# Three Sinkhorn chains (tiles 0 and 1, tile 2, tile 3) in place of two, with the mixing in three parts

**Profile.** How to read it: one execution, slowest core, us unless ns; L and a number is a source line. 1 busy time by engine, 2 the same in 40 slices (tenths; PEclk the granted TensorE clock), 3 DMA queues, 4 the chain that set the end, 5 groups by cost and what they waited for, 6 DMA issues and landing times.

```text
span 293.5 us, 3714 instructions; the slowest of 8 cores (285.0 to 293.5 us)
## 1 busy us (share of the span) xinstructions
PE 278.9 (95%) x1273; PEld 216.0 (74%) x1273; DVE 160.5 (55%) x733; ACT 106.5 (36%) x188; POOL 39.0 (13%) x48
## 2 busy tenths in 40 slices
PE   7189999999999999999999999999999999989995
PEld 7178888888788888888888788887898855445372
DVE  0145696235333018215009301687999999998855
ACT  2045666073241055223037413074546603314210
POOL 2711321211211121121120000000000000004000
PEclk9759999999999999999999999999999999999999
DMA  2799993232252223223212000000892990002407
GB/s 72 202 317 347 318 302 123 80 137 71 71 145 71 71 87 132 71 80 124 84 71 71 0 2 0 0 2 1 337 326 56 219 207 8 0 0 92 195 23 265
DMA packets 9570, 35.10 MB, mean 120 GB/s; under 512 B 1616, under 2 KB 1744, under 8 KB 8400
## 3 DMA queue, kind: packets, MB, share of 16 engines
q1 hardware_dynamic: 4944, 18.09, 20.3%
q0 software_dynamic: 4608, 16.78, 17.5%
HBM read 26.47 MB, written 4.19 MB: 104 GB/s over the span
## 4 chain that ended last, share of the span: by engine, by line
PE 68%; DVE 24%; DMA 5%; issue 1%; ACT 1%; DVEq 0%
PE acc L883 56%; PE acc L1078 5%; DVE vec L755 4%; DVE work L757 4%; DVE vec L753 4%; DVE work L751 4%; DVE vec L749 4%; DVE vec L747 3%; DMA w_raw<-wt,row_of 3%; DMA ids_sb<-ids 2%; PE acc L1052 2%; PE acc L1057 1%; PE logit_ps L922 1%; PE logit_ps L919 1%; PE turn_ps L900 1%
## 5 line engine op out<-in xcount | busy, mean ns | idle before, releaser
L613 DVE TENSOR_TENSOR w_lo<-w_raw,w_hi 128x1024 fp32r<-128x1024 f32 x32 | 38.5, 1221 | 56.6 <-ACT w_hi L356 49.9
L883 PE MATMUL acc<-x_hi,w_hi 128*128 128x512 f32 x176 | 68.6, 390 | 0.0
L883 PE MATMUL acc<-x_hi,w_lo 128*128 128x512 f32 x176 | 68.5, 389 | 0.0
L883 PE MATMUL acc<-x_lo,w_hi 128*128 128x512 f32 x176 | 68.5, 389 | 0.0
L312 POOL DMA_INDIRECT w_raw<-wt,row_of x32 | 34.9, 1091 | 117.7 <-PE acc L883 98.7
L883 PEld LDWEIGHTS acc<-x_hi,w_hi 128*128 128x128 f32 x176 | 33.0, 188 | 7.7
L883 PEld LDWEIGHTS acc<-x_lo,w_hi 128*128 128x128 f32 x176 | 33.0, 188 | 7.0
L883 PEld LDWEIGHTS acc<-x_hi,w_lo 128*128 128x128 f32 x176 | 33.0, 188 | 7.0
L356 ACT ACTIVATE w_hi<-w_raw 128x1024 fp32r<-128x1024 f32 x31 | 31.8, 1048 | 3.5 <-DMA w_raw<-wt,row_of 3.5
L883 PE MATMUL acc<-w_hi,x_hi 128*128 128x512 f32 x64 | 25.6, 399 | 0.0
L883 PE MATMUL acc<-w_hi,x_lo 128*128 128x512 f32 x64 | 25.0, 390 | 0.0
(11 more groups left out here) (162 smaller groups left out, 356.2 us busy)
## 6 DMA issues: line engine op xcount, KB each, us to landing
x_raw<-xt SPq DMA_DIRECT2D x8, 512.0 KB, 10.9
planes<-xr SPq DMA_DIRECT2D x4, 1024.0 KB, 9.8
grouped<-cond_rows SPq DMA_DIRECT2D x12, 256.0 KB, 5.8
out<-planes SPq DMA_DIRECT2D x4, 512.0 KB, 2.7
out<-planes SPq DMA_DIRECT2D x8, 256.0 KB, 2.1
wb_raw<-wb SPq DMA_DIRECT2D x1, 1024.0 KB, 16.4
grouped<-cond_last SPq DMA_DIRECT2D x4, 256.0 KB, 14.4
w_raw<-wt,row_of POOLq DMA_INDIRECT x32, 4.2
```

What stands on the lines that cost most here:

```text
L613: tt(w_lo[:, slot, :, :], w_raw[:, slot, :].rearrange("p (k c) -> p k c", k=UNIT_CHUNKS), w_hi[:, slot, :, :].bitcast(F32), ALU.subtract). ...
L883: mm = nc.tensor.matmul(acc[part][:], halves[a][:, cut], whole[b], start=(chunk == 0 and m == 0), stop=(chunk == CHUNKS - 1 and m == 2))
```

**Old kernel.**

| what | before |
|---|---|
| median of the timed runs | 295.22 us |
| the profiled execution's own time | 295.47 us |
| span of its slowest core | 293.5 us |
| spans of the 8 cores | 285.0 to 293.5 us |
| VectorE busy in that span | 160.5 us (55%) |
| TensorE busy (matmuls) | 278.9 us (95%) |
| ScalarE busy | 106.5 us (36%) |
| GpSimd busy | 39.0 us (13%) |
| chain that ended last, by engine | PE 68%, DVE 24%, DMA 5%, issue 1%, ACT 1% |

**Task.**

```python
def sinkhorn_log(logits, num_iters=50, tau=0.1):
    Z = logits / tau
    ...
    def step(carry, _):
        u, v = carry
        u = -logsumexp(Z + v[..., None, :], axis=-1)
        v = -logsumexp(Z + u[..., :, None], axis=-2)
        return ((u, v), None)
    ...
    return jnp.exp(Z + u[..., :, None] + v[..., None, :])

# x: (8, 512, 2048); c = the product of x with the adapter matrix of its sequence
x_norm = c * rsqrt(mean(c * c, axis=-1, keepdims=True) + RMS_EPS)
H_res_logits = (x_norm @ W_res.T).reshape(B, T, 4, 4) + H_res_base
H_pre = softmax(x_norm @ W_pre.T + H_pre_base)
H_post = softmax(x_norm @ W_post.T + H_post_base)
H_res = (1.0 - g) * I + g * sinkhorn_log(H_res_logits)        # g = sigmoid(gate)
streams = c.reshape(B, T, 4, 512)
y = einsum('btnc,btn->btc', streams, H_pre) @ W_branch
x_mixed = einsum('btij,btjc->btic', H_res, streams)
return x + (x_mixed + einsum('btc,btn->btnc', y, H_post)).reshape(B, T, 2048)
```

**Patch.** The four tiles go into three groups: tiles 0 and 1, tile 2, tile 3. Each group has its own chain of 313 steps, its own softmax heads and its own small tiles. VectorE runs 38 steps of chain 0 alone, then 48 rounds of one step of chain 1 and one of chain 0, and then rounds that take a step of chain 2, one of chain 1 and one of chain 0, as long as each has steps left. The mixing has three parts to match: GpSimd builds the block matrices of groups 0 and 1 as each chain ends (12 planes, copied out by ScalarE), and VectorE builds those of tile 3 and adds the base to its 4 planes. On TensorE, tile 2 is projected inside the last pass. ScalarE's order has the answers of the new chain between its other work.

```diff
 TAU = 0.1
 
 
-GROUPS = 2
-GROUP_TILES = TILES // GROUPS
+GROUP_TILES = ((0, 1), (2,), (3,))
+GROUPS = len(GROUP_TILES)
+GROUP_OF = [(g, m) for g, tiles in enumerate(GROUP_TILES) for m in range(len(tiles))]
+EARLY_TILES = TILES - len(GROUP_TILES[-1])
 FIRST_ITERATIONS, SECOND_ITERATIONS = 25, 25
 
 
 QUARTERS, QUARTER = 4, P // 4
 PLANES = TILES * QUARTERS
-GROUP_PLANES = PLANES // GROUPS
-KEPT = 2
-ADDED = GROUP_PLANES + KEPT
+FIRST_PLANES = len(GROUP_TILES[0]) * QUARTERS
+ADDED = EARLY_TILES * QUARTERS
 
 
 
@@ -60,13 +61,13 @@
 LAST_SPLIT = {LAST * PASS_UNITS + 4: (8,), LAST * PASS_UNITS + 5: (9,), UNITS - 1: (10, 11)}
 LAST_PROJECT = {5: 8, 6: 9, 8: 10, 10: 11}
 GATHER_STEP = 13
-TURN_TILE, PROJECT_TILE = {10: 0, 16: 1, 24: 2}, {14: 0, 18: 1}
+TURN_TILE, PROJECT_TILE = {10: 0, 16: 1, 24: 2}, {14: 0, 18: 1, 25: 2}
 CONSTANTS_AT = 6
 BY_PRODUCT = 2
-WARM_BLOCKS, WARM_STEPS, WARM_END = 18, 8, 12
+WARM_BLOCKS, WARM_STEPS, WARM_END = 18, 4, 12
 WARM_UP = 33
 
-ALONE_STEPS = 81
+ALONE_STEPS, PAIR_STEPS = 38, 48
 
 
 A, B, LOG_A, LOG_B, ROWMAX, COLMAX = range(6)
...
             whole = [P, quarters.stop - quarters.start, STREAMS, QUARTER]
-            weights = own[:, quarters, m * STREAMS:(m + 1) * STREAMS]
-            return tt(block[:, m, quarters, :].rearrange("p q (i k) -> p q i k", i=STREAMS),
+            weights = own_kern[g][:, quarters, m * STREAMS:(m + 1) * STREAMS]
+            return tt(mix_block[:, t, quarters, :].rearrange("p q (i k) -> p q i k", i=STREAMS),
                       weights.unsqueeze(3).to_broadcast(whole),
                       same_token[:].unsqueeze(1).unsqueeze(1).to_broadcast(whole), ALU.mult)
+
+        def token_logits(t):
+
+            bank = gather_ps if t < len(GROUP_TILES[0]) else logit_ps
+            at_column = (t if t < len(GROUP_TILES[0]) else t - len(GROUP_TILES[0])) * NLOGIT
+            return bank[:, at_column:at_column + NLOGIT]
+
+        def spread_at(g, quarter):
+
+            start = GROUP_TILES[g][0] * QUARTERS * NRES + quarter * size[g] * NRES
+            return start, start + size[g] * NRES
+
+        def spread_of(g):
+            start, stop = spread_at(g, 0)[0], spread_at(g, QUARTERS - 1)[1]
+            return logit_ps[:, start:stop].rearrange("p (q f j) -> p q f j", q=QUARTERS, j=STREAMS)
...
-            for n in range(0, GROUP_PLANES, 2):
-                sp.wait_ge(first_out, n + 2)
+            for n in range(0, ADDED, 2):
+                sp.wait_ge(copied_out, n + 2)
                 sp.dma_start(out[n // 2, :, :].rearrange("p (e c) -> p e c", c=C),
                              planes[:, n:n + 2, :]).then_inc(stored, 16)
-            for n in range(GROUP_PLANES, PLANES):
-                if n < ADDED:
-                    sp.wait_ge(kept_out, n - GROUP_PLANES + 1)
-                else:
-                    sp.wait_ge(added_out, n + 1 - ADDED)
+            for n in range(ADDED, PLANES):
+                sp.wait_ge(added_out, n + 1 - ADDED)
                 sp.dma_start(out[n // 2, :, n % 2 * C:(n % 2 + 1) * C], planes[:, n, :]
                              ).then_inc(stored, 16)
-            sp.wait_ge(stored, (GROUP_PLANES // 2 + GROUP_PLANES) * 16)
+            sp.wait_ge(stored, (ADDED // 2 + PLANES - ADDED) * 16)
...
+            for g in range(GROUPS - 1):
+                pool.wait_ge(spread_copied, g + 1)
+                spread, pairs = spread_kern[g], pair_kern[g]
+                tt(spread[:], spread[:], same_stream[:].unsqueeze(1).unsqueeze(1)
+                   .to_broadcast([P, QUARTERS, size[g] * STREAMS, STREAMS]), ALU.mult
+                   ).then_inc(own_step[g], 1)
+                pool.wait_ge(own_step[g], 1)
+                tt(pairs[:], spread[:, :, :, 0:2], spread[:, :, :, 2:4], ALU.add
+                   ).then_inc(own_step[g], 1)
+                pool.wait_ge(own_step[g], 2)
+                tt(own_kern[g][:].unsqueeze(3), pairs[:, :, :, 0:1], pairs[:, :, :, 1:2],
+                   ALU.add).then_inc(own_step[g], 1)
+                pool.wait_ge(own_step[g], 3)
+                for t in GROUP_TILES[g]:
+                    for q in range(0, QUARTERS, 2):
+                        block_of(tt, t, slice(q, q + 2)).then_inc(mix_block_ready, 1)
...
-            def copy_spread():
-                act.wait_ge(kern_spread, 1)
-                width = QUARTERS * GROUP_TILES * NRES
-                nc.scalar.activation(first_spread[:], logit_ps[:, 0:width].rearrange(
-                    "p (q f j) -> p q f j", q=QUARTERS, j=STREAMS), ACT.Copy
-                    ).then_inc(spread_copied, 1)
-
-            def copy_first_out(n):
+            def copy_spread(g):
+                act.wait_ge(kern_spread, g + 1)
+                nc.scalar.activation(spread_kern[g][:], spread_of(g), ACT.Copy
+                                     ).then_inc(spread_copied, 1)
+
+            def copy_out(n):
                 act.wait_ge(mixed, n + 1)
                 nc.scalar.activation(planes[:, n, :], mix_bank[n % len(mix_bank)][:], ACT.Copy
-                                     ).then_inc(first_out, 1)
-
-            def copy_kept_out(n):
-                act.wait_ge(mixed, n + 1)
-                nc.scalar.activation(planes[:, n, :], mix_bank[n % len(mix_bank)][:], ACT.Copy
-                                     ).then_inc(kept_out, 1)
+                                     ).then_inc(copied_out, 1)
 
             for u in range(PASS_UNITS):
                 x_high(u)
...
@@ -550,16 +556,19 @@
             answer_heads(0)
             evacuate_last(2)
             copy_last_turned(2)
+            answer_rms(1)
             spread_pre(0)
+            answer_kernel(1)
             spread_pre(1)
+            answer_heads(1)
             spread_post(0)
             spread_post(1)
             evacuate_last(3)
             copy_last_turned(3)
-            answer_rms(1)
-            answer_kernel(1)
+            answer_rms(2)
+            answer_kernel(2)
             copy_rows(0)
-            answer_heads(1)
+            answer_heads(2)
             copy_rows(1)
             pre_high(0)
             pre_high(1)
@@ -585,21 +594,25 @@
             pre_low(3)
             copy_y(2)
             copy_y(3)
+            answer_row_logs(2)
+            answer_column_logs(2)
+            answer_anew(2)
             for n in range(ADDED, PLANES):
                 copy_base(n)
-            copy_spread()
-            for n in range(GROUP_PLANES):
-                copy_first_out(n)
-            for n in range(GROUP_PLANES, ADDED):
-                copy_kept_out(n)
+            copy_spread(0)
+            for n in range(FIRST_PLANES):
+                copy_out(n)
+            copy_spread(1)
+            for n in range(FIRST_PLANES, ADDED):
+                copy_out(n)
 
         @block.vector
         def _(dve):
             tt, reduce = nc.vector.tensor_tensor, nc.vector.tensor_reduce
             scalars, stt = nc.vector.tensor_scalar, nc.vector.scalar_tensor_tensor
-            heads_done = [0, 0]
-            done = [0, 0]
-            asked = [0, 0]
+            heads_done = [0] * GROUPS
+            done = [0] * GROUPS
+            asked = [0] * GROUPS
 
...
@@ -803,26 +816,24 @@
                 ins.then_inc(head_step[g], 1)
                 heads_done[g] += 1
 
-            def second_blocks():
+            def last_blocks():
 
                 dve.wait_ge(rows_turned, JOBS)
                 dve.wait_ge(kern_spread, GROUPS)
                 dve.wait_ge(masks_ready, 3)
-                width = QUARTERS * GROUP_TILES * NRES
-                tt(spread_kern[:], logit_ps[:, width:2 * width].rearrange(
-                    "p (q f j) -> p q f j", q=QUARTERS, j=STREAMS),
+                last = GROUPS - 1
+                tt(spread_kern[last][:], spread_of(last),
                    same_stream[:].unsqueeze(1).unsqueeze(1).to_broadcast(
-                       [P, QUARTERS, GROUP_TILES * STREAMS, STREAMS]), ALU.mult
-                   ).then_inc(own_step, 1)
-                dve.wait_ge(own_step, 1)
-                reduce(own_kern[:], spread_kern[:], AX, ALU.add).then_inc(own_step, 1)
-                dve.wait_ge(own_step, 2)
+                       [P, QUARTERS, size[last] * STREAMS, STREAMS]), ALU.mult
+                   ).then_inc(own_step[last], 1)
+                dve.wait_ge(own_step[last], 1)
+                reduce(own_kern[last][:], spread_kern[last][:], AX, ALU.add
+                       ).then_inc(own_step[last], 1)
+                dve.wait_ge(own_step[last], 2)
                 dve.wait_ge(acc_done, STREAMS * TILES)
-
-                for m in range(GROUP_TILES):
+                for t in GROUP_TILES[last]:
                     for q in range(0, QUARTERS, 2):
-                        block_of(tt, late_block, m, own_kern, slice(q, q + 2)
-                                 ).then_inc(late_block_ready, 1)
+                        block_of(tt, t, slice(q, q + 2)).then_inc(late_block_ready, 1)
 
             def add_base(n):
```

(161 more changed lines are left out.)

28 lines of the change are left out of this document (6 added, 22 removed).

**After the run.** New time over old: 1.0507, so slower.

The changed kernel takes 309.74 us (median; 308.88 to 311.06), against 295.04 us for the kernel before: a ratio of 1.0507, 95% interval 1.0481 to 1.0533. It is slower by 5%, beyond the upper end of the forecast range (302 us).

A forecast was written before the change was run, and what follows sets the result against it. VectorE's Sinkhorn chains were taken to bound the last 90 us, the end being the last chain's 313 steps plus its tail. Terms -3.6 + 4.5 - 1.7 + 1.3 + 0.5 = +1.0 us gave 296.2 us, between 291.5 and 302.

The forecast's parts named there:

- chains 4.6 us longer: VectorE's chains: longer triple rounds +4.5 us, shorter last rounds -1.7, later last-chain start +1.3, extra waits and GpSimd round +0.5.
- the strongest rival: VectorE: three instructions take 0.28 to 0.30 us every triple round, chain ends 11 us later before savings; slower chance 0.12.
- the sum: Whole kernel: -3.6 + 4.5 - 1.7 + 1.3 + 0.5 = +1.0 us, no change within 2%, chance 0.81.
- The tail term of -3.6 us: Behind the last chain: 4 planes mixed instead of 8 at 0.86 us each save 3.4 us, smaller blocks perhaps 0.2.
- Rounds of three on VectorE: Third instruction in about 227 last-chain rounds: 0.252 us a round against 0.232, +4.5 us, +0 to +11 possible.
- 4.5 + 0.5 = 5.0 us: VectorE: +4.5 us for rounds of three, +0.5 us for extra log waits and another GpSimd block round beside it.
- -1.7 us: VectorE's last 86 rounds: only small instructions, 0.17 against 0.19 us for 16 against 32 elements, saving 1.7 us.
- The start of the last chain: After tile 2's squares at 193.6 us, 48 rounds with ScalarE answers: start at 206 us against some 204.8, +1.3 us.

**Why the prediction was wrong.**

The prediction took the last chain and a shorter tail for the whole path: chains 4.6 us longer, tail 3.6 us shorter, 296 us in all, with 303 us as the strongest rival, should VectorE's rounds of three be slow. The change took 309.74 us against 295.04, and the main cause is one that the sum had no term for: **the work that TensorE has between the end of chain 0 and the spreading of the last chain's matrices, 31.4 us on the slowest core, is longer than the 18.6 us between the ends of chain 0 and chain 2.** TensorE takes its work in a fixed order, so chain 2's matrices, ready at 285.7 us, were spread from 298.5 us, 12.8 us late.

**The step that failed: that four planes behind the last chain cost half of eight, with TensorE standing ready.** The tail term of -3.6 us was right for the tail alone: from the start of the last spreading to the end of the span the kernel before took 12.6 us and the changed one 9.2 us. It held only if TensorE was free when the last chain ended; that wait was put at nothing, and it is 12.8 us. Before, TensorE had finished its queue 2.6 us ahead of the last chain's end; that was all the slack there was. (TensorE's busy time in the last 60 us of before is not largely filler: filler transposes are 5.6 us of 54.9 us.) The change put into this queue:

- the bases of two more planes (3.4 us; matmul pairs at 0.86 us, two a plane), which before were summed ahead of chain 0's end;
- the four mixes of tile 2 (3.4 us at full clock), which before lay behind the end of the last chain;
- a second spreading with ScalarE's copy and GpSimd's blocks in series, 3.0 us from 289.84 to 292.79 us, behind the bases though chain 1 had ended at 275.7 us;
- two stretches at half clock: TensorE had nothing to do for 5.8 us ahead of chain 0's end and for 2.0 us during GpSimd's blocks, and behind each the granted clock was 0.5 (1.2 GHz, the lower of its two levels). The spreading of chain 0 took 1.92 us instead of 0.97, 18 fillers 4.10 us instead of 2.19, and single matmuls of the mixes up to 1.22 us instead of 0.59 us.

It also shortened the time that the queue has: chain 0 ended 19.8 us ahead of the last chain before and 18.6 us after. The Trainium skill says in "TensorE: Matmul & The Clock Gate", section "Step-by-step: what each phase is for", that TensorE's matmuls stay in program order and only weight loads are pulled ahead; the trace agrees: the spreading of chain 2 is issued after the last mix of tile 2, though its input had lain ready for 12.8 us. The same page, section "What's actually happening", has an idle TensorE fall to half of its 2.4 GHz; the trace agrees with its granted 0.5 behind 5.8 us without a matmul, and it fell as far behind the 2.0 us.

**What the runs showed.** With filler transposes that kept the clock at 1.00 ahead of chain 0's end the kernel took 307.13 us, so the clock there is worth 2.6 us and most of the queue stands without its loss (VectorE still waited 9.9 us for the last spreading, after 13.8 us). With chain 1 spread ahead of the bases of tile 2 it took 306.21 us, 3.5 us less than the changed kernel. With the 6.9 us of base matmuls of tile 2's four planes left out, and with them a part of the output, it took 304.09 us, 5.65 us less, though 2.7 us of them had run while VectorE was still in chain 2: that is what a queue that sets the end does. With that filler and without these base matmuls it took 301.03 us, and with more filler while GpSimd builds tile 2's blocks 299.14 us; there the queue was 19.5 us, VectorE waited 1.2 us on every core as in the kernel before, TensorE was ready as chain 2 ended, and the span ended 9.2 us later, the tail that the prediction had supposed.

**Rounds of three on VectorE: right in kind, and the sum near by luck in part.** The estimate was 0.252 us a round. In ten microseconds of three chains (213 to 223 us) VectorE ran 123 instructions, 0.244 us a round, against 0.232 us with two chains. Over all 227 rounds of three, from the last chain's first step to chain 0's end, it took 60.7 us, 0.267 us a round with head steps and waits for ScalarE's answers in it, where the kernel before took 56.0 us for 232 rounds of two, 0.241 us each: +5.9 us, where the sum had 4.5 + 0.5 = 5.0 us. The last chain's steps behind chain 0's end took 18.6 us for 86 where they took 19.8 us for 81: -2.4 us where the sum had -1.7 us. The two misses nearly cancel: chain 2 took 79.3 us from its first step to its end, the last chain of before 75.8 us, +3.5 us, where the sum had 4.5 - 1.7 + 0.5 = +3.3 us. A dependent step on 16 elements took 0.21 us where one on 32 took 0.232 us, as supposed. The strong rival, rounds of 0.28 to 0.30 us throughout, is refuted by both rates, and the chain ended 4.9 us later and not 11 us.

**The start of the last chain: mis-sized.** The prediction had the last chain start 1.3 us later. In the span of these two cores it was +1.4 us, but chain 0 of the changed kernel happened to start 1.4 us earlier there (179.9 against 181.3 us). From chain 0's first step to the last chain's first step is 23.7 us before and 26.5 us after, within 0.1 us on the four cores looked at of each: +2.8 us. VectorE takes its steps in a fixed order, so each answer that chain 1's first steps wait for also holds chain 0 up:

```profile
193.72 0.15 DVE L709 TENSOR_SCALAR rate<-rate 128x1 f32<-128x1 f32 x1 [0.97 <-ACT rate L445]
...
195.63 0.23 DVE L719 SCALAR_TENSOR_TENSOR logit<-logit_ps,rate,base_z 128x16 f32<-128x16 f32 x1 [1.14 <-PE logit_ps L969]
...
198.99 0.16 DVE L811 TENSOR_REDUCE head_vec<-logit 128x2 f32<-128x8 f32 x1 [0.56 <-ACT logit L460]
```

Counted from chain 0's first step, then, the chains cost 2.8 + 3.5 = 6.3 us. With the shorter tail of -3.4 us that leaves +2.9 us even with TensorE free; the run nearest to that, with filler in both idle stretches and without the bases of tile 2's planes, measured 299.14 us against 294.85 us for the kernel before, +4.3 us, and its chains took 106.6 us from chain 0's first step to chain 2's end where those of the changed kernel took 105.8 and those of before 99.5. So the change doesn't pay even with the queue out of the way, and the prediction's central figure of 296 us was some 3 us low for that case too.

That run's chains were another 0.8 us longer behind chain 0's end (19.4 us from there to chain 2's end, against 18.6 us). The long instructions of VectorE there ran beside GpSimd's work; while tile 2's blocks were built, one (a step of chain 2) took 0.52 us where its like took 0.17 us; the second row is the building of the blocks on GpSimd:

```profile
282.62 0.52 DVE L770 TENSOR_TENSOR work<-kern,vec 128x16 f32<-128x16 f32 x1
```
```profile
282.50 1.19 POOL L238 TENSOR_TENSOR mix_block<-own_kern,same_token 128x256 f32<-128x256 f32 x2
```

In the changed kernel GpSimd builds these blocks from 292.12 us, when chain 2 has long ended. So tile 2's blocks, once they come in time, seem to cost the last chain some of what they gain; no run tested this alone.

**The reckoning** on the profiled cores: chains +6.3 us, spreading late by 12.8 us where it was 0.1 us, tail behind it -3.4 us, chain 0's earlier start -1.4 us: 6.3 + 12.7 - 3.4 - 1.4 = +14.2 us, the difference of the spans, 307.7 - 293.5.

**What to carry to other kernels.**

When work is moved from behind a last event to before it, add up the queue of the engine that will carry it, from the event that starts the queue to the one that ends the kernel, and compare it with the time between the two: here 2.6 us of slack stood against two more bases, four mixes and a second round through three engines. In that sum count every hand-over in series (spreading, copy, blocks) at its latency and each idle stretch with the clock that follows it, and issue such a hand-over ahead of independent work rather than behind it. Chains taken in turn share one engine's order, so a chain that starts early makes all of them wait for its first answers.

**What the runs showed of the hardware that was not expected.**

In the kernel with the filler and without the bases of tile 2's planes, an idle time of only 2.1 us of TensorE, while GpSimd built blocks, was followed by mixes at 1.7 us instead of 0.86 us; with filler in the same place they took 0.86 us again, and the median fell from 301.03 to 299.14 us. VectorE issued the small instructions of three independent chains (4 to 32 elements a partition) at one in 0.081 us, 123 in 10 us, though most were recorded as taking 0.13 to 0.20 us.
